# Graph aggregation and mixture of experts: keys of their own for edges into the first 128 nodes, 14 gathered chunks per block, 28-column spans

**Trace summary.** How to read it: one execution, slowest core, us unless ns; L and a number is a source line. 1 busy time by engine, 2 the same in 40 slices (tenths; PEclk the granted TensorE clock), 3 DMA queues, 4 the chain that set the end, 5 groups by cost and what they waited for, 6 DMA issues and landing times.

```text
span 782.9 us, 16787 instructions
## 1 busy us (share of the span) xinstructions
PE 665.1 (85%) x5330; PEld 513.3 (66%) x5330; DVE 528.9 (68%) x1670; ACT 327.6 (42%) x789; POOL 509.6 (65%) x516
## 2 busy tenths in 40 slices
PE   4944999996267999988899998999999999999897
PEld 2222656553024777777787887887778788887785
DVE  7899888873523667766666676777666667767553
ACT  0580323442002444444455444444454445444454
POOL 5002587655577777777777777777777777777710
PEclk9556999998556999999999999999999999999999
DMA  8557961111133333333333333333333333333310
GB/s 260 182 151 101 83 86 31 32 31 45 52 104 106 103 110 112 114 109 109 110 112 109 104 110 108 114 109 108 112 111 112 111 105 109 109 110 110 109 35 14
DMA packets 49678, 79.25 MB, mean 101 GB/s; under 512 B 14715, under 2 KB 35920, under 8 KB 49648
## 3 DMA queue, kind: packets, MB, share of 16 engines
q0 software_dynamic: 25552, 60.33, 30.0%
q1 hardware_dynamic: 24096, 18.55, 8.3%
HBM read 71.05 MB, written 7.79 MB: 101 GB/s over the span
## 4 chain that ended last, share of the span: by engine, by line
POOL 31%; PE 30%; issue 17%; DMA 11%; DVE 8%; ACT 1%; POOLq 1%; DVEq 0%; SPq 0%; ACTq 0%
POOL stage L530 30%; DMA stage<-h_scratch,gidx 9%; PE pagg L1137 7%; PE py L1219 6%; PE pagg L1163 5%; PE ph L1210 4%; DVE stage L741 2%; PE py L1125 2%; DMA h_scratch<-onehot 1%; PE pmisc L1199 1%; PE ptr L1125 1%; POOL rec_scratch L505 1%; DVE stage L737 1%; PE pmisc L1077 1%; DVE onehot L565 1%
## 5 line engine op out<-in xcount | busy, mean ns | idle before, releaser
L530 POOL DMA_INDIRECT stage<-h_scratch,gidx x425 | 413.0, 972 | 134.1 <-issue 122.2
L1050 ACT ACTIVATE onehot<-ph,b1T,fac 128x128 f32<-128x128 f32 x400 | 161.0, 453 | 266.0 <-PE ph L1210 264.4
L1163 PE MATMUL pagg<-stage 128*128 128x256 f16 x1275 | 197.5, 283 | 74.0 <-DMA stage<-h_scratch,gidx 71.3
L1219 PE MATMUL py<-w2s,onehot 128*128 128x256 f32 x800 | 208.6, 383 | 1.5 <-ACT onehot L1050 1.5
L1163 PEld LDWEIGHTS pagg<-stage 128*128 128x128 f16 x1275 | 123.8, 114 | 115.5 <-issue 77.3
L910 DVE SCALAR_TENSOR_TENSOR onehot<-py,sm,onehot 128x256 f32<-128x256 f32 x200 | 96.2, 481 | 125.5 <-PE py L1219 121.6
L1210 PEld LDWEIGHTS ph<-onehot,w1p 128*128 128x128 f16 x2400 | 151.4, 98 | 28.6
L1210 PE MATMUL ph<-onehot,w1p 128*128 128x128 f16 x2400 | 167.3, 219 | 0.0
L1219 PEld LDWEIGHTS py<-w2s,onehot 128*128 128x128 f32 x800 | 136.3, 190 | 13.4 <-ACT onehot L1050 2.1
L505 POOL DMA_INDIRECT rec_scratch<-cellrow,placeof x56 | 83.3, 1487 | 52.8 <-ACT cellrow L981 37.9
L1137 PE MATMUL pagg<-stage 128*128 128x256 f16 x392 | 98.3, 407 | 21.5 <-DVE stage L741 21.5
(11 more groups left out here) (209 smaller groups left out, 606.6 us busy)
## 6 DMA issues: line engine op xcount, KB each, us to landing
stage<-h_scratch,gidx POOLq DMA_INDIRECT x425, 2.8
xpb<-in_L_gnn_b POOLq DMA_DIRECT2D x1, 3200.0 KB, 48.5
h_scratch<-onehot SPq DMA_DIRECT2D x25, 128.0 KB, 1.8
xpb<-in_x SPq DMA_DIRECT2D x1, 3125.0 KB
out<-onehot SPq DMA_DIRECT2D x25, 125.0 KB
xt<-in_x SPq DMA_DIRECT2D x1, 3072.0 KB
w1s<-in_L_ffn_w SPq DMA_DIRECT2D x1, 2048.0 KB, 11.5
w2s<-in_L_ffn_w SPq DMA_DIRECT2D x1, 2048.0 KB, 16.1
```

Of the source, the lines that this page charges most:

```text
L530: pool.indirect_dma_start(G[:, c, :, :].rearrange("p s d -> p (s d)"), None, h_dram[:, :], bass.IndirectOffsetOnAxis(ap=gidx[:, q, c:c + 1 ...
L1050: ins = a.activation(hT[:, e % 2, m, :], ph[e % 2][:, m * P:(m + 1) * P], ACT.Gelu, bias=b1T[:, e * KC + m:e * KC + m + 1], scale=fac[:, 3:4])
L1163: ins = t.matmul(psum, lhsT=weights[s], rhs=rows[:, r, :], start=(first and n == 0), stop=(last and n == len(PARTS) - 1))
L1219: ins = t.matmul(py[e % 2][:, 0:D], lhsT=hT[:, e % 2, m, :], rhs=w2s[:, e * KC + m, :], start=(m == 0), stop=(m == KC - 1))
```

**Old kernel.**

- median of 3 runs: 785.72 us
- profiled execution: time; span: 784.63 us; 782.9 us
- busy: TensorE, VectorE, GpSimd, ScalarE: 665.1, 528.9, 509.6, 327.6 us
- chain that ended last: GpSimd, TensorE, issue, DMA, VectorE: 31%, 30%, 17%, 11%, 8%
- first one-hot of the sort (L735) starts: 44.93 us
- last scatter's DMA starts: 199.04 us
- in the chain, first and last gather from h: 212.82 us, 746.12 us

**Computes.**

```python
def reference(x, src, dst, edge_weight, weight, b, router_w, w1, b1, w2, b2):
    h = layernorm(x) @ weight                      # x: 3125 x 256
    msgs = edge_weight[:, None] * h[dst]           # 50000 edges
    x = x + segment_sum(msgs, src, 3125) + b
    tokens = layernorm(x)
    rw, re = top_k(softmax(tokens @ router_w.T), 2)   # 8 experts
    combine = scatter(rw / rw.sum(-1), re)
    out = tokens
    for e in range(8):
        out = out + combine[:, e:e+1] * (gelu(tokens @ w1[e] + b1[e]) @ w2[e] + b2[e])
    return x + out

# setup_inputs: src is drawn evenly over the 3125 nodes, dst = int(3125 * uniform ** 2);
# the edges are sorted by dst before src and dst are handed over.
```

**Patch.** Edges whose dst is below 128 get keys 0 to 24 (by block), all others keys 25 to 49. A block's 4 hot chunks are not gathered: TensorE builds from their one-hots a dense 128 x 128 block (weights summed by dst and src), which is split into two halves and multiplied with the first 128 rows of the table, kept in SBUF. Only 14 chunks of the other edges are gathered. A span is 28 columns and 512 slots (before 56 and 1024); the places of the cells come from small matmuls, and the table's rows begin with the first span.

```diff
-CHUNKS = 17
-SPAN = 56
+HOT_CHUNKS = 4
+CHUNKS = 14
+SPAN = 28
...
-    cap = CHUNKS * 128
-    cells = (edges + spans * BLOCKS * (CELL - 1)) // CELL - cap // CELL
-    return spans, cap, -(-cells * CELL // 128) + BLOCKS - 1, 1024
+    regions = BLOCKS * (HOT_CHUNKS + CHUNKS) * 128 // CELL
+    cells = (edges + spans * 2 * BLOCKS * (CELL - 1)) // CELL
+    return spans, regions, -(-cells * CELL // 128) + 2 * BLOCKS, 512
...
                 wait(sp, s_apart, b - 1)
-                sp.dma_start(recb[:, q, :, :].rearrange("p c w -> p (c w)"),
-                             rec_dram[bass.ds(b * CAPC, CAPC), :].rearrange("k w -> (k w)").rearrange("(p n) -> p n", p=P))\
-                  .then_inc(s_rec[q], 16)
+                for at, cells, chunks in ((b * CAPH, CAPH, slice(0, HC)), (b * CAPC + COLD0, CAPC, slice(HC, HC + CH))):
+                    sp.dma_start(recb[:, q, chunks, :].rearrange("p c w -> p (c w)"),
+                                 rec_dram[bass.ds(at, cells), :].rearrange("k w -> (k w)").rearrange("(p n) -> p n", p=P))\
+                      .then_inc(s_rec[q], 16)
...
-            for k in range(NB):
-                v.tensor_scalar(onehot[:, k, :], blk[:, :], float(k), None, ALU.is_equal).then_inc(s_onehot, 1)
+            dve.wait_ge(s_edges, 96)
+            chain(v.tensor_scalar(key[:, :], dst_i[:, :], float(P), float(NB), ALU.is_ge, ALU.mult))
+            chain(v.tensor_tensor(key[:, :], key[:, :], blk[:, :], ALU.add))
+            for k in range(KEYS):
+                v.tensor_scalar(onehot[:, k, :], key[:, :], float(k), None, ALU.is_equal).then_inc(s_onehot, 1)
...
+                elif 16 <= k < 16 + NS:
+                    v.tensor_scalar(reaches[:, k - 16, :], cell_row[:, :], first_k[0:NK, k - 16:k - 15], None, ALU.is_ge)\
+                     .then_inc(s_reach, 1)
...
+            for k in range(KEYS):
                 beside_take(k)
                 dve.wait_ge(s_pos, k + 1)
                 v.copy_predicated(posf[:, :], onehot[:, k, :].bitcast(i16), ring[k % NR][:, 0:EC]).then_inc(s_taken, 1)
                 dve.wait_ge(s_taken, k + 1)
...
-                v.tensor_copy(placeof[:, :, :], place[:, :, :]).then_inc(s_place, 1)
+                dve.wait_ge(s_where, 1)
+                sums = ptr[:, 0:NS * GR * 6].rearrange("p (c t h) -> p c t h", t=3, h=2)
+                chain(v.tensor_copy(place[:, :, :], sums[:, :, :, 1]))
+                chain(v.scalar_tensor_tensor(place[:, :, :], sums[:, :, :, 0], 64.0, place[:, :, :], ALU.mult, ALU.add))
+                chain(v.tensor_tensor(place[:, :, 0], place[:, :, 0], cellnum[:, :, :].rearrange("p s g -> p (s g)"), ALU.add))
+                chain(v.tensor_tensor(behind[:, :], place[:, :, 0], place[:, :, 1], ALU.is_ge))
+                chain(v.tensor_tensor(behind[:, :], behind[:, :], place[:, :, 2], ALU.mult))
+                v.tensor_tensor(placeof[:, :, :].rearrange("p s g -> p (s g)"), place[:, :, 0], behind[:, :], ALU.add).then_inc(s_place, 1)
 
...
             def batch(n):
 
-                cols = slice(n * BW, (n + 1) * BW)
+                cols = slice(n * SW, (n + 1) * SW)
...
+            STEPS = 3 + 3 * SG
 
             def select(b, q, todo):
 
                 for i in todo:
-                    g, part = (i - 2) // 3, (i - 2) % 3
-                    if i < 2:
-                        v.tensor_tensor(equal[:, i, :, :], iota4[:, :, :], per_row(q, 0, i), ALU.is_equal).then_inc(s_eq, 1)
-                    elif g < CG and part < 2:
+                    g, part = (i - 3) // 3, (i - 3) % 3
+                    if i == 1:
+                        v.tensor_tensor(L[:, q, :, :], hot_node[:, :, :], per_row(q, FD - 1, 0), ALU.is_equal).then_inc(s_L, 1)
+                    elif i < 3:
+                        v.tensor_tensor(equal[:, i // 2, :, :], iota4[:, :, :], per_row(q, 0, i // 2), ALU.is_equal).then_inc(s_eq, 1)
+                    elif part < 2:
                         if part == 0:
-                            dve.wait_ge(s_eq, CG * b + g + 1)
+                            dve.wait_ge(s_eq, SG * b + g + 1)
                         v.tensor_tensor(S[:, q, part, g, :, :], equal[:, g, :, :], per_row(q, 1 + part, g), ALU.mult).then_inc(s_S, 1)
-                    elif g + 2 < CG:
+                    elif g + 2 < SG:
                         v.tensor_tensor(equal[:, g + 2, :, :], iota4[:, :, :], per_row(q, 0, g + 2), ALU.is_equal).then_inc(s_eq, 1)
-                    elif g >= CG:
-                        v.tensor_scalar(S1[:, q, part, :], iota4[:, :, 0], recs[:, q, 0:1], recs[:, q, 1 + part:2 + part],
-                                        ALU.is_equal, ALU.mult).then_inc(s_S, 1)
-
+
+            def rest_of_hot(b, q):
+
+                dve.wait_ge(s_Ahi, b + 1)
+                v.tensor_tensor(Alo[:, q, :], pagg[q][:, D:D + P], Ahi[:, q, :], ALU.subtract).then_inc(s_Alo, 1)
...
+                    if ahead and e == 5:
+                        rest_of_hot(b + 1, 1 - q)
+                    select_next(5 if e == 0 else 2)
                 select_next(STEPS)
...
+            def round_hot(b, q):
+                act.wait_ge(s_A, b + 1)
+                a.copy(Ahi[:, q, :], pagg[q][:, D:D + P]).then_inc(s_Ahi, 1)
...
+                    if agg and not (isinstance(b, int) and b + 1 == NB) and e == 4:
+                        round_hot(b + 1, 1 - q)
...
+            pe.wait_ge(s_reach, NS)
+            for s in range(NS):
+                for g in range(GR):
+                    c = s * GR + g
+                    ins = t.matmul(ptr[:, c * 6:c * 6 + 6], lhsT=reaches[:, s, g * P:(g + 1) * P], rhs=stepT[:, s, :], start=True, stop=True)
+            ins.then_inc(s_where, 1)
...
+            for s in range(NS):
                 q = s % 2
-                if n % BT == 0:
-                    if s == 1:
-                        pe.wait_ge(s_setC, 2)
-                    wait(pe, s_rows, s - 1)
-                pe.wait_ge(s_ready, n + 1)
-                for c in range(BW):
-                    ins = t.matmul(pagg[q][:, 0:FD * HI], lhsT=laneoh[:, n % 2, c // J, :, c % J],
-                                   rhs=moving[:, n % 2, :, c // J, :, c % J],
-                                   start=(n % BT == 0 and c == 0), stop=(n % BT == BT - 1 and c == BW - 1))
-                    if c == BW - 1:
+                if s == 1:
+                    pe.wait_ge(s_setC, 2)
+                wait(pe, s_rows, s - 1)
+                pe.wait_ge(s_ready, s + 1)
+                for c in range(SW):
...
+            def build_hot(b, q):
+
+                wait(pe, s_x1, b - 1)
+                pe.wait_ge(s_L, b + 1)
+                pe.wait_ge(s_S, SB * b + 2)
+                for j in range(J):
+                    for s in range(2):
+                        ins = t.matmul(pagg[q][:, D:D + P], lhsT=L[:, q, :, j], rhs=S[:, q, s, 0, :, j],
+                                       start=(j == 0 and s == 0), stop=(j == J - 1 and s == 1))
+                ins.then_inc(s_A, 1)
+
+            def sum_hot(b, q):
+
+                pe.wait_ge(s_Alo, b + 1)
+                for n, (rows, part) in enumerate(((Ahi, 0), (Ahi, 1), (Alo, 0))):
+                    t.matmul(pagg[q][:, 0:D], lhsT=rows[:, q, :], rhs=hot[:, part, :], start=(n == 0), stop=False)
+
             def aggregate(b, q, chunks):
 
                 for c in chunks:
                     if c == 0:
-                        wait(pe, s_x1, b - 1)
-                    g = c // J
+                        sum_hot(b, q)
+                    g, j = 1 + c // J, c % J
                     pe.wait_ge(s_S, SB * b + 2 * (g + 1))
                     pe.wait_ge(s_G[c], (b + 1) * 16)
-                    weights = [S[:, q, s, g, :, c % J] if g < CG else S1[:, q, s, :] for s in range(2)]
-                    sum_rows(pagg[q][:, 0:D], weights, G[:, c, :, :], c == 0, c == CH - 1).then_inc(s_mm, 1)
-
+                    sum_rows(pagg[q][:, 0:D], [S[:, q, s, g, :, j] for s in range(2)], G[:, c, :, :], False, c == CH - 1).then_inc(s_mm, 1)
...
+                    if agg and not (isinstance(b, int) and b + 1 == NB) and e == 3:
+                        build_hot(b + 1, 1 - q)
```

More of the change, by code:

```diff
@@ L38, in build_gnn_moe @@
     NB = BLOCKS
-    NK = NB + 1
+    KEYS = 2 * NB
+    NK = KEYS + 1
     BN = N // NB
@@ L45, in build_gnn_moe @@
     J = 4
[L46 to L49, removed]
+    BG = SW // J
     FD = 4
[L51 to L54, removed]
+    HC = HOT_CHUNKS
+    CH = CHUNKS
+    CG = -(-CH // J)
+    SG = 1 + CG
+    CAPH = HC * P // CELL
+    CAPC = CH * P // CELL
+    COLD0 = NB * CAPH
     CC = P // CELL
-    OV0 = NB * CAPC
     DUMP = OV0 + OV * CC
@@ L59, in build_gnn_moe @@
     LR = N - (LB - 1) * P
-    KD = 32
-    KR = KD + NB
+    KD = 64
+    KR = KD + KEYS
     MIDDLE = 1562.0
@@ L109, in build_gnn_moe @@
         upto_k = sb("upto_k", [NK, NS])
[L110 to L113, removed]
+        over_k = sb("over_k", [NK, 1])
+        moves = sb("moves", [NK, NS + 2])
```

(131 more changed lines are left out.)

232 lines of the change are left out of this document (94 added, 138 removed).

**Estimate beforehand.** GpSimd's gathers were taken to bind the blocks, TensorE close behind and setting the pace afterwards. 785.7 less 40 us in the blocks and 16 us net in the front gives 730 us, 8 in 10 between 706 and 754.

**Effect.** Change in run time: -6.5%.

The changed kernel took 733.5 us (median of 4 runs, 731.0 to 736.5) beside 784.5 us (782.7 to 785.9) for the kernel before: a ratio of 0.9353, 95% interval 0.9308 to 0.9399, so 51 us less. The forecast was 730 us.

What follows compares the result with a forecast made beforehand.

Steps and rivals of the forecast that it cites:

- the blocks' gain: In the 25 blocks: two opening blocks save 3.7 us each and 23 save 1.5 us, about 40 us.
- the front: Work ahead of the blocks: 31 us longer up to the sort, sort 47 us shorter, net 16 us gained.
- TensorE takes over: In the blocks: GpSimd needs 17.6 us with 14 gathers, TensorE's matmuls stay about even, so TensorE sets 19.8 us.
- The gathers' saving: In the blocks: 17 gathers at 1.26 us make 21.4 us, 14 make 17.6 us; only part reaches the end.
- Key rounds: In the front: one-hots 8 us, copying places behind TensorE at half clock 21 us, waiting for dst 2 us: +31 us.
- Sort: In the front's 157 us sort: TensorE and VectorE below 90 us, 56 scatters bind at 98 plus 12 lead-in: -47 us.
- The way to end slower: In the blocks: round trip holds TensorE 2 us each, period 21.5 us, sort recovers 20 of 31: 800 us; slower 0.04.

**Why the prediction was right, and where its terms were off.**

The time of 730 us was right (733.5 us), and so was the mechanism that was to carry most of it, the gathers. That the sum came within 4 us is luck: of its two terms the blocks' gain was put 10 us too small (40 us, measured 50 us) and the front's 16 us too large (16 us, measured 0.4 us), and the two errors nearly cancel.

**Main cause: three gathers less per block.** In the kernel before, GpSimd issued 17 indirect gathers per block. From 213 to 748 us the gathers (406.9 us), the pauses of 0.3 us between them (120.7 us) and its waits for TensorE (7.0 us) fill 534.6 of 535 us, while the DMA engines were busy for 0.38 of the time. The blocks went at GpSimd's pace, 21.80 us. With 14 gathers it has time to spare, and TensorE's own work sets 19.88 us. 24 such differences are 46 of the 50 us. Two runs show it from both sides: the kernel before with 14 gathers and nothing else changed took 725.2 us; the changed kernel with three gathers more per block, into a tile that nobody reads, took 784.3 us, which is the time before (ratio 0.9997). The dense block, the split keys and the shorter spans together bring no time themselves; they are what allows three gathers to be left out without losing edges.

**TensorE takes over: right, its size partly by chance.** The forecast took TensorE's busy share (368.4 of 400 us) of a period of 21.3 us, 19.6 us, called the matmuls lost and gained about even, and had TensorE set the pace at 19.8 us. It was 19.88 us. But of the true period, 21.80 us, the same share would be 20.1 us, and in the kernel before with 14 gathers, where TensorE is busy without a gap, its old work takes 19.45 us: a period too short made up for a share too high. This is a part of one block of the chain of the changed kernel (start us, us, what):

```profile
304.84 0.33 PE pagg L1219 x3
...
311.55 0.62 PE pmisc L1251 x2
312.17 1.05 PE pagg L1211 x8
313.22 0.66 PE pagg L1200 x6
313.88 0.86 PE py L1271 x4
314.74 0.67 PE ph L1262 x12
315.41 0.33 PE pagg L1200 x3
315.74 0.22 PE ptr L1235 x2
315.96 1.08 PE py L1271 x4
```

From 311.55 us on there is nothing but TensorE, piece on piece. It reads the price of the dense block too: 1.05 us to build it (L1211) and 0.33 us to multiply it (L1219), against three chunks at 0.33 us each (three matmuls of L1200). So the nine matmuls lost and the eleven gained are not quite even: 0.4 us per block more, and the kernel before with 14 gathers, at 19.45 us, is that much faster.

**The gathers' saving: right in kind, too small.** The forecast priced a gather at 1.26 us from busy time and issue, which makes 21.4 us for 17, and took TensorE's 19.8 us from a period of 21.3 us: 1.5 us saved in most blocks. The block sums show 21.80 us. The term that was mis-sized is thus the period of before, put together from the gathers' price instead of read from a line that comes once per block. The price leaves out the 7.0 us of waits for TensorE, 0.3 us per block; the last 0.1 us stays open. Measured are 1.9 us saved per block and 50 us with the first block, where the forecast had 40 us.

**The front: wrong.** The forecast was 31 us more for the key rounds and 47 us less for the sort, so 16 us gained. Measured from the first one-hot of the sort (44.93 us before, 72.76 us after) it is 27.8 us more for the keys, and from there to the first gather 160.0 us before and 131.7 us after, 28.2 us less: 0.4 us gained. (The cells' places, which VectorE looked up from 52 to 60 us in the kernel before, are now mostly made within the key rounds, so a part of both figures is work moved across that mark.)

- Key rounds: the size was near, its reason was not. The copies of places were to run behind TensorE at half clock. The mean clock was 0.76 and 0.67, and of the chain from 42 to 67 us VectorE's copies (L700) make 62% and its comparisons for the places (L672) 18%: there VectorE sets the pace.
- Sort: the step that failed is that the 56 scatters bind at 98 us, with about 12 us of lead-in. The lead-in took 19.9 us (first scatter at 92.62 us): TensorE's first span now holds the first table row, which waits for ScalarE's second pass over x, and that pass waits for the end of the key rounds. From the first scatter to the end of the last it took 106.5 us. GpSimd's own work in it, 75.1 us and 15.2 us of issue, is even below 98 us; 16.2 us are waits for cells, 8.3 us of them in one piece. A span is now half as large, there are buffers for two, and they stay full while scatters land late beside the bias's 3.2 MB.

With that transfer cut to one block in 25 the kernel took 725.3 us, with ScalarE's pass moved ahead as well 720.6 us: 13 us together. The kernel before issues the same transfer at 60.9 us and its pass over x waits for the key rounds too, and what the two cuts would give there was not tried. So they show what holds the changed front up, not that it is why the new front is no shorter than the old one.

**The way to end slower: not seen.** The forecast named the dense block's round trip (VectorE, TensorE, ScalarE, VectorE), which might hold TensorE up by 2 us per block and end at 800 us. In the changed kernel TensorE was busy for all of 300 to 650 us. VectorE is close, though: without the dense block's matmuls the kernel took 731.3 us, which can't be told from the 733.5 us with them, since TensorE then waits about once per block for VectorE's normalised tokens. Only with the hot edges' four operations gone from VectorE too did it take 710.4 us. So two limits lie at nearly the same period (19.88 us with the dense block on TensorE, 19.82 us without it).

The Trainium skill, page "Perfetto Trace Analysis", section "DMA Instruction — SWDGE (GPSIMD)", says that the profiled end of such an instruction is when the last descriptor is written, not when the data has moved. The trace agrees: a gather is 0.97 us on GpSimd and its rows land 2.8 us after issue (median of the kernel before), so at one gather per 1.27 us the next is issued before the rows of the last have landed.

**What to carry to other kernels.**

When one engine issues every transfer, as GpSimd here at 1.27 us per gather, count issues per block, and ask what other engine could do a part of them; the gain then ends at the next engine's own work, which the chain gives piece by piece. Take the period from a line that comes once per block, first and last start. A front that is made of several engines' steps can't be summed from busy times: look for what its first step and its buffers wait for.

**What the runs showed of the hardware that was not expected.**

- A matmul with 128 moving columns whose operands are both read with a step of four elements takes 0.115 to 0.13 us (L1178: 7 in 0.80 us; L1211: 8 in 1.05 us), as long as one with 256 moving columns read in a row (L1200: 3 in 0.33 us at full clock). In the kernel before the same step with 256 moving columns took twice that (L1137: 7 in 1.59 us), with a stationary operand of the same size, so the time goes with the moving columns. And it does not go with the clock: 7 of L1178 took 0.80 us at a granted clock of 0.50 (85.6 us) and 0.82 us at 1.00 (89.3 us), 7 of L1137 1.59 us at 0.50 (78.7 us) and 1.58 us at 1.00 (82.0 us).
- One accumulating transfer of 3.2 MB on GpSimd's queue takes 49.5 us, and scatters issued from 60 to 115 us, most of them during it, land after 11.0 us (median) instead of 2.5 us with the transfer cut.
- Two scatters in a row took 4.5 and 5.0 us of GpSimd's time at 126 and 131 us in the changed kernel, and 5.6 and 5.0 us with the small bias add, so the bias is not the reason. In the changed kernel they end at 130.6 and 135.9 us, each 0.2 us after the last operation of a run of VectorE's that makes a span's one-hots (L747 to L759, 125.1 to 130.5 and 130.4 to 135.7 us). That VectorE holds them up was not tried, and other scatters beside such runs took 1 to 3 us.
